# Four graph layers in one kernel: another order of the steps in the second message stage

## What was changed

In layer 2's build alone, VectorE takes moments and scale and offset of group g first, then the messages of g-2, then the leak of g-1 (before: leak, messages, moments). ScalarE takes the root of g first, then the slopes of g-1, the rows of g and the sums of g-2 (before: slopes, sums, root, rows). TensorE does the sums of g-2, the transposes of g and then the messages of g-1 (before: sums, messages, transposes); the order of TensorE and the place of `sums_out` behind `rows` hold for layer 1's build too. In the drain, VectorE's messages of the last group but one come ahead of the last leak.

```diff
--- before.py
+++ after.py
@@ -741,15 +741,17 @@
                     nc.vector.tensor_tensor(hid[:, s, i, :], p_hid[i][:, :], pre[:, i, :], ALU.max).then_inc(hid_ready, 1)
 
             def step(g, k, s):
-                if two and past(g, 1):
-                    leak(g - 1, 1 - s)
-                if past(g, 2):
+                if not two and past(g, 2):
                     messages(g - 2, s)
                 dve.wait_ge(src_in[s], 16 * T * (k + 1))
                 dve.wait_ge(dst_in[s], 16 * T * (k + 1))
                 if two:
                     moments(g, s)
                     affine(g, s)
+                    if past(g, 2):
+                        messages(g - 2, s)
+                    if past(g, 1):
+                        leak(g - 1, 1 - s)
                 else:
                     nc.vector.tensor_scalar(isq_src[:, bass.ds(T * g, T)], x_src[:, s, :, D + 2], 0.0, None,
                                             ALU.add).then_inc(isq_ready, 1)
@@ -757,9 +759,9 @@
                 if past(g, 2):
                     stage_targets(nc, dve, K, g - 2, s, targets_all, added, not two)
             sweep(dve, groups, step)
+            messages(groups - 2, (groups - 2) % 2)
             if two:
                 leak(groups - 1, (groups - 1) % 2)
-            messages(groups - 2, (groups - 2) % 2)
             messages(groups - 1, (groups - 1) % 2)
             for g in (groups - 2, groups - 1):
                 stage_targets(nc, dve, K, g, g % 2, targets_all, added, not two)
@@ -811,6 +813,8 @@
                 last.then_inc(u_ready, 1)
 
             def step(g, k, s):
+                if two:
+                    root(g, s)
                 if past(g, 1):
                     if two:
                         slopes(g - 1)
@@ -818,11 +822,9 @@
                         hidden(g - 1, 1 - s)
                     if ahead(g, groups):
                         attributes(g + 1, 1 - s)
+                rows(g, k, s)
                 if past(g, 2):
                     sums_out(g - 2, s)
-                if two:
-                    root(g, s)
-                rows(g, k, s)
                 act.wait_ge(flipped, g + 1)
                 if past(g, 2):
                     act.wait_ge(hid_made, C * (g - 1))
@@ -866,8 +868,6 @@
             def step(g, k, s):
                 if past(g, 2):
                     sum_equal(g - 2, s)
-                if past(g, 1):
-                    to_messages(g - 1, 1 - s)
                 pe.wait_ge(u_ready, g + 1)
                 if past(g, 1):
                     pe.wait_ge(src_t_ready, g)
@@ -876,6 +876,8 @@
                     nc.tensor.transpose(p_src[:, j * P:(j + 1) * P], u[:, s, j, :], c["ident"][:, :])
                     last = nc.tensor.transpose(p_dst[:, j * P:(j + 1) * P], u[:, s, T + j, :], c["ident"][:, :])
                 last.then_inc(flipped, 1)
+                if past(g, 1):
+                    to_messages(g - 1, 1 - s)
                 pe.wait_ge(src_t_ready, g + 1)
                 pe.wait_ge(dst_t_ready, g + 1)
                 pe.wait_ge(attr_in[s], 16 * (k + 1))
```

## The computation

```python
def _L2_gnn_ref(x, edge_index, dist_embedding, ln1_g, ln1_b, ln2_g, ln2_b, conv_w1, conv_b1, conv_w2, conv_b2, ...):
    src, dst = (edge_index[0], edge_index[1])
    x_ = _layer_norm(x, ln1_g, ln1_b)
    feat = jnp.concatenate([x_[dst], x_[src], dist_embedding], axis=-1)
    m = jax.nn.leaky_relu(feat @ conv_w1 + conv_b1, NEG_SLOPE)
    m = m @ conv_w2 + conv_b2
    agg = jax.ops.segment_sum(m, dst, num_segments=x.shape[0])
    x = x + agg
    x_ = _layer_norm(x, ln2_g, ln2_b)
    x_ = jax.nn.leaky_relu(x_ @ ff_w1 + ff_b1, NEG_SLOPE) @ ff_w2 + ff_b2
    return x + x_

edge_index = jnp.stack([src, dst])
h = jnp.maximum(_layernorm(x, axis=-1), 0.0)
x = x + _L0_gnn_ref(h, L0_gnn_beta, edge_index)
h = jnp.maximum(_layernorm(x, axis=-1), 0.0)
x = x + _L1_gnn_ref(h, edge_index, edge_attr_4, ...)
h = jnp.maximum(_layernorm(x, axis=-1), 0.0)
x = x + _L2_gnn_ref(h, edge_index, edge_attr_64, ...)
h = jnp.maximum(_layernorm(x, axis=-1), 0.0)
x = x + _L3_gnn_ref(h, edge_index, L3_gnn_W)
return x
```

## Baseline

| what | value |
|---|---|
| median of three runs | 5508.4 us (5507.57 to 5523.3) |
| profiled execution: its own time | 5512.0 us |
| profiled execution: span of the trace | 5510.4 us |
| busy TensorE / VectorE / ScalarE / GpSimd | 3342.8 / 2445.0 / 2605.0 / 2915.7 us |
| granted TensorE clock, mean of the span | 0.763 |
| hidden chunk, L886, one matmul instruction | 811 ns mean |
| slope, L787 | 597 ns mean, 147 times |
| larger of the two, L741 | 692 ns mean, 147 times; 735.4 us idle before it |

### One profiled run, no edit

The page is one execution under the profiler, slowest core; times in us unless marked ns, Lnnn a source line. Parts: engine busy times, 40 slices in busy tenths (PEclk is TensorE's granted clock), DMA queues, the critical chain, the costliest instruction groups (busy, mean ns, idle before and its releaser), DMA issues. The chain is left out here.

```text
span 5510.4 us, 64103 instructions
## 1 busy us (share of the span) xinstructions
PE 3342.8 (61%) x13916; PEld 2183.6 (40%) x13916; DVE 2445.0 (44%) x8681; ACT 2605.0 (47%) x6425; POOL 2915.7 (53%) x2552
## 2 busy tenths in 40 slices
PE   1212221554666665899977777777769999922222
PEld 1212111222333333455544444444447777722222
DVE  3444442995222221688872222222238888821111
ACT  3555654664332332788873233323339999900000
POOL 4777776114777777222225655565521111167776
PEclk8555555997666666999998777777779999965555
DMA  7334433774333333556552222222223444333333
GB/s 265 90 85 88 90 84 76 240 235 125 61 58 60 61 59 49 165 205 205 202 173 52 51 49 50 50 50 49 50 59 136 142 141 142 117 79 59 59 61 46
DMA packets 382547, 567.11 MB, mean 103 GB/s; under 512 B 88418, under 2 KB 192039, under 8 KB 380828
## 3 DMA queue, kind: packets, MB, share of 16 engines
q0 software_dynamic: 180320, 219.93, 20.3%
q1 hardware_dynamic: 194950, 312.71, 17.6%
q10 hardware_dynamic: 7222, 33.88, 1.6%
HBM read 307.63 MB, written 258.63 MB: 103 GB/s over the span
## 5 line engine op out<-in xcount | busy, mean ns | idle before, releaser
L264 POOL DMA_INDIRECT agg<-msg_out,msg_target x392 | 629.7, 1606 | 458.4 <-issue 379.8
L240 PE MATMUL att_sums<-att_val,att_same 128*128 128x130 f32 x784 | 184.6, 429 | 751.3 <-ACT att_val L434 397.7
L240 PEld LDWEIGHTS att_sums<-att_val,att_same 128*128 128x128 f32 x784 | 171.8, 331 | 763.8 <-issue 763.8
L240 PE MATMUL conv_sums<-conv_x_dst,conv_same 128*128 128x128 f32 x784 | 179.7, 422 | 466.2 <-DMA conv_x_dst<-xw,conv_idx 225.4
L741 DVE TENSOR_TENSOR msg_hid<-msg_p_hid,msg_pre 128x512 f32<-128x512 f32 x147 | 101.7, 692 | 735.4 <-ACT msg_pre L787 735.4
L967 POOL TENSOR_TENSOR gru_inv<-gru_var,power 128x4 f32<-128x4 f32 x98 | 146.8, 1498 | 511.2 <-DVE gru_var L1004 511.2
L1198 POOL DMA_DIRECT2D out_rows<-ff_res x98 | 53.1, 542 | 638.1 <-ACT ff_xw L1362 636.4
L876 PE MATMUL msg_p_src<-ident,msg_u 128*128 128x128 f32 x392 | 131.8, 357 | 408.0 <-ACT msg_u L810 408.0
L240 PE MATMUL msg_p_sum<-msg_msg,msg_same 128*128 128x128 f32 x1568 | 309.4, 378 | 99.7 <-DVE msg_msg L733 99.7
L240 PEld LDWEIGHTS msg_p_sum<-msg_msg,msg_same 128*128 128x128 f32 x1568 | 289.6, 285 | 195.2 <-issue 116.6
L264 POOL DMA_INDIRECT out_rows<-conv_out,conv_target x196 | 315.2, 1608 | 86.4 <-issue 67.8
(11 more groups left out here) (177 smaller groups left out, 10195.3 us busy)
## 6 DMA issues: line engine op xcount, KB each, us to landing
x<-natt_x POOLq DMA_DIRECT2D x98, 262.0 KB, 2.8
gru_x<-x SPq DMA_DIRECT2D x98, 262.0 KB, 2.7
natt_agg<-agg SPq DMA_DIRECT2D x98, 260.0 KB, 3.1
agg<-zero SPq DMA_DIRECT2D x49, 512.0 KB
natt_x<-in_x SPq DMA_DIRECT2D x98, 256.0 KB, 2.9
msg_row<-in_dst_row SPq DMA_DIRECT2D x98, 256.0 KB, 3.3
gru_agg<-agg SPq DMA_DIRECT2D x98, 256.0 KB, 3.2
xb<-gru_xb SPq DMA_DIRECT2D x98, 256.0 KB, 3.3
```

What stands on the lines that cost most here:

```text
L240: product = nc.tensor.matmul(sums[:, j, 0:columns], K.same[:, s, i, (j - first) * P:(j - first + 1) * P], rows[:, s, i, :], start=(i == fi ...
L264: pool.indirect_dma_start(table[:, :], bass.IndirectOffsetOnAxis(ap=K.target[:, s, j:j + 1], axis=0), out[:, s, j, :], None, compute_op=AL ...
```

## On the chip

The edit saved 5.4% of the run time.

The changed kernel takes 5214.06 us (median; 5213.39 to 5216.31), against 5508.36 us before: a ratio of 0.946, with a 95% interval of 0.9444 to 0.9477. The profiled execution has a span of 5213.0 us, 297.4 us less than before, and a mean granted clock of 0.793 (0.763 before).

The account below looks back on a forecast made before the run. TensorE with its waits was taken to bound the second message stage, GpSimd's 17.6 us as floor; 48 x (23.7 - 18.3) is 260 us, less a little for start and drain, giving 5,252 us, 8 times in 10 between 5,215 and 5,315.

Parts of the forecast that it names:

- TensorE sets the pace of the kernel before: Second message stage: TensorE, not GpSimd, bounds the 23.7 us step, with 18.0 us busy and 5.6 us in three waits.
- the messages' wait goes and 0.6 us of the rows' wait stays: TensorE's second-stage step: sums start at once, saving 2.01 us; about 0.6 us of the 2.02 us rows' wait stays.
- some 4 us later, as forecast: Second stage: rows take some 4 us after the last slope, while TensorE spends 3.51 us on the sums.
- the message products behind the transposes cover the copies: TensorE's second-stage step: 2.84 us of message products cover ScalarE's two copies out of PSUM, so 1.58 us go.
- TensorE's work stays 18.0 us a step: Second stage: TensorE's busy time stays 18.0 us a step; the granted clock of 0.78 may rise somewhat.
- the 18.3 us of the forecast: Second-stage step taken for the forecast, between about 18.6 us by TensorE and GpSimd's floor of 17.6 us.
- the 18.6 us from which the forecast started: Second-stage step by TensorE: 18.0 us of work plus 0.6 us left of the rows' wait.
- GpSimd's 17.6 us is the floor: Second stage: GpSimd's eight gathers and four additions per group allow no step under 17.6 us, the first stage's pace.
- The low end of the range, 5,215 us: Whole kernel: lower end of the 5,215 to 5,315 us range, given 8 times in 10.
- The forecast of 5,252 us: Whole kernel: predicted time, with chance 0.93 of being faster by over 0.3%.
- 4 us were set aside for the start and the drain of the stage: Second stage: a little of the 260 us gain was expected to go in its start and drain.
- The way to the other side: Granted clock falls as gaps move, TensorE's 18.0 us grows to over 24: about 5,530 us; chance 0.03 slower by over 0.3%.

## Review

### Why the direction was right and the size too small

**What happened.** The changed kernel took 5214.06 us, 0.946 of before (0.9444 to 0.9477). The main cause is VectorE's and ScalarE's new orders in the second message stage: with TensorE's part of the change undone the kernel took 5213.78 us, the same. They take the older groups' work (leak, sums) out of the chain that starts a new group, so that TensorE waits less: with these two orders alone it is idle 3.4 us a step instead of 5.7. Its granted clock rises with that, from 0.78 to 0.94 (0.90 with the whole change), and a step of the stage falls from 23.73 us until GpSimd's gathers and additions stop it at 17.67 us. How the gain divides between VectorE and ScalarE is not shown, but for one part: VectorE's messages ahead of the leak, alone, took 5351.6 us against 5511.9 us, which is 160 us.

**That TensorE sets the pace of the kernel before, with waits of 2.01 us for VectorE's messages, 2.02 us for ScalarE's rows and 1.58 us for ScalarE's copies of the flipped rows: right, but not the whole account.** Taking the first wait away alone (messages ahead of the leak) shortened a step by 3.25 us, of which the wait is 2.01 us. The rest is the sums, which then ran in 1.95 us instead of 3.51, less 0.34 us by which the rows' wait grew.

**That the messages' wait goes and 0.6 us of the rows' wait stays: not so in the changed kernel.** The messages' wait is still 68.4 us in 34 steps, 2.0 us a step, because VectorE's messages now come behind moments that wait for gathered rows; GpSimd, and not this wait, sets the step there. Where half of the additions were left out and GpSimd was no longer the limit, the sums did start at once, and the rows came some 4 us later, as forecast. But the sums took 1.95 us of these and not 3.51, so TensorE waited 2.19 us.

**That the message products behind the transposes cover the copies, so that 1.58 us go: the cover is real, its worth beside the other two orders is none.** GpSimd set the step with TensorE's new order and without it (17.67 and 17.66 us). In the kernel before, with TensorE's order alone changed, the copies' wait went and the rows' wait grew to 4.70 us, and idle time per step rose by over a microsecond. It still brought 77 us (5434.6 against 5511.5 us), through the clock: TensorE's work fell from 18.0 to 15.5 us a step, as the hidden products began at the higher clock and the sums took 2.05 us instead of 3.51.

**That TensorE's work stays 18.0 us a step, while the clock may rise somewhat: this is the step that failed.** The 18.0 us were taken from the busy share of the kernel before, in which part of the products ran at half the rate. After the change it was 14.9 us, at a clock of 0.90: two matmul instructions of the first hidden chunk took 1.02 us, not 2.04. With 18.0 us of work no step could have come down to 17.67 us; with 14.9 us TensorE fell below GpSimd, and the step ended at GpSimd's 17.67 us and not at the 18.3 us of the forecast. Of the 6.06 us by which a step fell, TensorE's work is 3.1 us and its idle time 2.9 us.

How much can hang on the clock was shown by keeping the old order and filling TensorE's waits with products that nobody reads: the clock went to 1.00, all waits for other engines stayed, and the kernel still fell to 5308.6 us, 19.58 us a step, 4.15 us less than before. That is not the change's own share, since its clock was 0.90 and other products ran slow. How the gain of the new orders splits into waits and clock stays open: the new orders at the old clock, the 18.6 us from which the forecast started, were not tried, as the clock changed in every run that changed the waits.

The Trainium skill, "TensorE: Matmul & The Clock Gate", Part 1, says that the slower clock is the default state and activity releases it, with 1.2 and 2.4 GHz as its two states. The traces agree: two 128x512 matmul instructions take 1.02 us in one part of a step and 1.9 to 2.0 us in another, and the stage with a mean clock of 0.78 went to 1.00 with its idle time filled.

**That GpSimd's 17.6 us is the floor: right, and the likeliest case should have been put there.** With two of its four additions left out, the changed kernel fell to 5172.5 us, 17.09 us a step, so GpSimd was the limit. It is a near one: at 17.09 us TensorE was the limit again, at a clock of 0.90, with message products of 4.4 us behind a wait of 2.2 us. The time at the floor could be worked out beforehand: 5508.4 - 48 x (23.73 - 17.6) is 5,214 us. The low end of the range, 5,215 us, lies on it, as if it were the luckiest case, and the measured time fell 1 us below.

**The sum.** The forecast of 5,252 us was 38 us too high: 48 x (18.3 - 17.67) is 30 us from the step, 4 us were set aside for the start and the drain of the stage and did not come, and the first message stage was 3.8 us shorter, which had been taken as none. That stage has TensorE's new order too: it took 836.9 to 839.9 us in the four kernels with that order and 840.2 to 844.9 us in the four with the old one, each in one profiled execution. That points to the order; why is not shown, and the whole change is no faster than VectorE's and ScalarE's part alone.

**The way to the other side** (a falling clock that eats the gaps) did not come: the granted clock was 0.90 in the changed kernel's window and 0.83 to 1.00 in those of the six experiments, against 0.78. A little of it is there all the same: 0.90 with TensorE's new order is below the 0.94 without it.

### What to carry to other kernels

Where TensorE's granted clock is well under 1, do not carry its busy time over as a fixed cost: here 18.0 us a step became 14.9 when the waits were moved and shortened, so work out the case with the work at the higher clock too. Work out the time at the next engine's floor before choosing the likeliest case, and put that case on the floor when the mechanism has room to reach it. In a pipeline over groups, try letting each engine first do what starts a new group's chain, and then the older groups' work: on VectorE and ScalarE it was worth the whole gain here, on TensorE nothing beside them.

### What the runs showed of the hardware that was not expected

With gaps of about 2 us in a step of 20 to 24 us, TensorE ran at the lower clock for part of each step, and which products were hit changed with where the gaps lay: the sums and the first hidden products with three gaps of 1.6 to 2.0 us (granted clock 0.78), the first hidden products alone without the first of these gaps (0.83), the transposes and some message products with gaps of 2.1 and 4.7 us (0.88). Useless products in the gaps of the second message stage brought the whole kernel to 0.9632 of its time (0.9615 to 0.9648). A product of two 128x128 float32 operands is two matmul instructions in the trace, 0.22 us at the higher clock (16 of them in 3.57 us), which made the fillers twice as long as meant.
